# Cross-attention and mixture of experts on one core: expert tiles of 128 tokens in place of 256, down projection three tiles behind, unordered scatters

## What was changed

A tile has 128 rows, so the most tiles there can be is 71. All four hidden chunks of a tile go through one bank at a time (tiles alternate between two), one silu, one product and one split do a whole tile. The down projection of tile j-3 follows the gates of tile j, with its expert number loaded again. There are four buffers of hidden values and four of weighed results. Each of the 15 groups of padding rows has its own 128 rows in `ys`, so no two scatters write the same row and none waits for another. Seven spare tiles of padding stand behind the regions. Padding rows are made later, in memory that has come free.

```diff
+YR = 4
+LAG = 3
-TW = 256
+TW = P
...
-        slots = nc.dram_tensor("slots", [DUMP + TW, RW], F32, kind="Internal").ap()
-        ys = nc.dram_tensor("ys", [2 * T + TW, P], F32, kind="Internal").ap()
+        slots = nc.dram_tensor("slots", [DUMP + (E - 1) * TW, RW], F32, kind="Internal").ap()
+        ys = nc.dram_tensor("ys", [2 * T + (2 * E - 1) * TW, P], F32, kind="Internal").ap()
...
         def padding(queue, experts):

+            queue.wait_ge(s_padr, 1)
             queue.wait_ge(s_tab, 1)
             for e in experts:
                 r = queue.value_load(padi[0:1, e:e + 1], min_val=0, max_val=DUMP - TW)
-                queue.dma_start(slots[bass.ds(r, TW), :].rearrange("(h p) c -> p h c", p=P), pad[:]).then_inc(s_padw, 16)
+                queue.dma_start(slots[bass.ds(r, TW), :], pad_rows[e]).then_inc(s_padw, 16)
...
+            pool.wait_ge(s_wsc, 24)
+            pool.memset(stage[:], 0.0).then_inc(s_zero, 1)
+            pool.wait_ge(s_kv, NG)
+            pool.memset(ctxT[:], 0.0).then_inc(s_zero, 1)
+            pool.wait_ge(s_zero, 4)
+            for i in range(2 * E - 1):
+                ins = pool.tensor_scalar(pad_rows[i][:, P:P + 1].bitcast(I32), tokf[:, 0:1], 2.0 * T + i * TW, None, ALU.add)
+            ins.then_inc(s_padr, 1)
+            pool.wait_ge(s_padr, 1)
+            pool.dma_start(slots[DUMP:DUMP + (E - 1) * TW, :].rearrange("(n p) c -> p n c", p=P),
+                           stage[:, 0:(E - 1) * RW].rearrange("p (n c) -> p n c", c=RW)).then_inc(s_dump, 16)
...
-            def add(j, ring, par, before):
-
-                pool.wait_ge(s_yw, j + 1)
-                if not (isinstance(before, int) and before == 0):
-                    settle(pool, s_add[(ring - 1) % XR], before, s_spare_pool)
-                for h in range(2):
-                    pool.indirect_dma_start(
-                        out=ys[:, :],
-                        out_offset=bass.IndirectOffsetOnAxis(ap=xt[:, ring, h, P:P + 1].bitcast(I32), axis=0),
-                        in_=yw[:, par, h, :], in_offset=None).then_inc(s_add[ring], 16)
+            def add(j, ring, y):
+
+                settle(pool, s_yw, j + 1, s_spare_pool)
+                pool.indirect_dma_start(
+                    out=ys[:, :], out_offset=bass.IndirectOffsetOnAxis(ap=xt[:, ring, P:P + 1].bitcast(I32), axis=0),
+                    in_=yw[:, y, :], in_offset=None).then_inc(s_add[ring], 16)

             for j in range(XR):
-                add(j, j, j % 2, 32 if j else 0)
+                add(j, j, j % YR)
...
                 pe.wait_ge(s_xt[ring], count)
                 after(pe, s_th, j - 1)
                 after(pe, s_tl, j - 1)
-                bank = M0 if par == 0 else M1
-                for k in range(2):
-                    mm = pe.transpose(bank[:, k * P:k * P + P], xt[:, ring, k, 0:P], identf[:])
-                mm.then_inc(s_tT, 1)
-
-            def gate_up(j, e, hf, par):
-                n = j * 2 + hf
-                for (ps, wh, wl, free, done) in ((S[:, hf, :], wgh, wgl, s_sg, s_g), (S[:, 2 + hf, :], wuh, wul, s_h, s_u)):
-                    after(pe, free, n - 1)
-                    for c in range(2):
-                        col = (2 * hf + c) * P
-                        dst = ps[:, c * TW:c * TW + TW]
-                        w_h = wh[:, bass.ds(e, 1), col:col + P].rearrange("p a m -> p (a m)")
-                        w_l = wl[:, bass.ds(e, 1), col:col + P].rearrange("p a m -> p (a m)")
+                pe.transpose((M0 if par == 0 else M1)[:, 0:P], xt[:, ring, 0:P], identf[:]).then_inc(s_tT, 1)
+
+            def gate_up(j, e, par):
+                pe.wait_ge(s_th, j + 1)
+                pe.wait_ge(s_tl, j + 1)
+                for (ps, wh, wl, free, done) in ((S[:, par, :], wgh, wgl, s_sg, s_g), (S[:, 2 + par, :], wuh, wul, s_h, s_u)):
+                    after(pe, free, j - 1)
+                    for c in range(FC):
+                        dst = ps[:, c * P:c * P + P]
+                        w_h = wh[:, bass.ds(e, 1), c * P:c * P + P].rearrange("p a m -> p (a m)")
+                        w_l = wl[:, bass.ds(e, 1), c * P:c * P + P].rearrange("p a m -> p (a m)")
                         pe.matmul(dst, w_h, xth[:, par], start=True, stop=False)
                         pe.matmul(dst, w_h, xtl[:, par], start=False, stop=False)
                         mm = pe.matmul(dst, w_l, xth[:, par], start=False, stop=True)
                     mm.then_inc(done, 1)

-            def down(j, par, e):
-                pe.wait_ge(s_hl, j * 2 + 2)
+            def down(j, ring, e):
+
+                pe.wait_ge(s_hl, j + 1)
                 after(pe, s_yw, j - 1)
-
-
                 for c in range(FC):
                     w_h, w_l = (t[:, bass.ds(e, 1), c, :].rearrange("p a d -> p (a d)") for t in (wdh, wdl))
                     for k, (h, w) in enumerate(((hidh, w_h), (hidl, w_h), (hidh, w_l))):
-                        for th in range(2):
-                            mm = pe.matmul(PT[:, par, th * P:th * P + P], h[:, 2 * par + c // 2, c % 2, th * P:th * P + P], w,
-                                           start=(c + k + th == 0), stop=(c == FC - 1 and k == 2), skip_group_check=True)
+                        mm = pe.matmul(PT[:, ring % 2, 0:P], h[:, ring % 4, c, :], w,
+                                       start=(c + k == 0), stop=(c == FC - 1 and k == 2))
                 mm.then_inc(s_y, 1)

             def expert(j):
                 return pe.value_load(eidi[0:1, bass.ds(j, 1)], min_val=0, max_val=E - 1)

-            def tile(j, r, c1, e, e_last, more=False):
-
-                par = r % 2
-                pe.wait_ge(s_th, j + 1)
-                pe.wait_ge(s_tl, j + 1)
-                gate_up(j, e, 0, par)
+            def tile(j, r, c1, first=False):
+
+                gate_up(j, expert(j), r % 2)
                 if c1 is not None:
-                    turn_tile(j + 1, (r + 1) % XR, 1 - par, c1)
-                e_next = expert(j + 1) if more else None
-                gate_up(j, e, 1, par)
-                if e_last is not None:
-                    down(j - 1, 1 - par, e_last)
-                return e_next
+                    turn_tile(j + 1, (r + 1) % XR, (r + 1) % 2, c1)
+                if not first:
+                    down(j - LAG, (r - LAG) % XR, expert(j - LAG))

             turn_tile(0, 0, 0, 16)
-            e, e_last = expert(0), None
             for j in range(XR):
-                e, e_last = tile(j, j, 16 if j < XR - 1 else 32, e, e_last, more=j < XR - 1), e
+                tile(j, j, 16 if j < XR - 1 else 32, first=j < LAG)
             with pe.Fori(1, NT // XR) as h:
-                e, e_last = expert(h * XR), expert(h * XR - 1)
                 for r in range(XR):
-                    e, e_last = tile(h * XR + r, r, h * 16 + (16 if r < XR - 1 else 32), e, e_last, more=r < XR - 1), e
-            e, e_last = expert(NT // XR * XR), expert(NT // XR * XR - 1)
+                    tile(h * XR + r, r, h * 16 + (16 if r < XR - 1 else 32))
             for j in range(NT // XR * XR, NT):
-                e, e_last = tile(j, j % XR, 16 * ((j + 1) // XR + 1) if j < NT - 1 else None, e, e_last, more=j < NT - 1), e
-            down(NT - 1, (NT - 1) % 2, e_last)
+                tile(j, j % XR, 16 * ((j + 1) // XR + 1) if j < NT - 1 else None)
+            for j in range(NT - LAG, NT):
+                down(j, j % XR, expert(j))
...
             def tile_high(j, par):
                 act.wait_ge(s_tT, j + 1)
-                after(act, s_u, j * 2 - 2)
-                act.activation(xth[:, par], (M0 if par == 0 else M1)[:, 0:TW], ACT.Identity).then_inc(s_th, 1)
-
-            def silu(j, hf):
-                act.wait_ge(s_g, j * 2 + (hf + 1))
-                after(act, s_h, j * 2 + (hf - 1))
-                act.activation(sg[:, hf, :], S[:, hf, :], ACT.Silu, scale=1.0 / WSCALE).then_inc(s_sg, 1)
-
-            def hidden_high(j, hf, par):
-                act.wait_ge(s_h, j * 2 + (hf + 1))
-                after(act, s_y, j - 1)
-                act.activation(hidh[:, 2 * par + hf], hid[:, 2 * par + hf], ACT.Identity).then_inc(s_hh, 1)
-
-            def weigh(j, ring, par, left):
+                after(act, s_u, j - 1)
+                act.activation(xth[:, par], (M0 if par == 0 else M1)[:, 0:P], ACT.Identity).then_inc(s_th, 1)
+
+            def silu(j, par):
+                act.wait_ge(s_g, j + 1)
+                after(act, s_h, j - 1)
+                act.activation(sg[:, par, :], S[:, par, :], ACT.Silu, scale=1.0 / WSCALE).then_inc(s_sg, 1)
+
+            def hidden_high(j, ring):
+                act.wait_ge(s_h, j + 1)
+                after(act, s_y, j - 3)
+                act.activation(hidh[:, ring % 4].rearrange("p c t -> p (c t)"), hid[:, ring % 4], ACT.Identity).then_inc(s_hh, 1)
+
+            def weigh(j, ring, left):

                 act.wait_ge(s_y, j + 1)
-                after(act, s_add[(ring - 2) % XR], left)
-                for h in range(2):
```

(163 more changed lines are left out.)

1 line of the change is left out of this document (removed).

## The program it belongs to

```python
def _moe_forward(x, gate_w, wg, wu, wd):          # 4096 tokens of 128, 8 experts of width 512, 2 per token
    logits = x_flat @ gate_w.T
    top_v, top_i = jax.lax.top_k(logits, 2)
    probs = jax.nn.softmax(top_v)
    combine = jnp.einsum('tk,tke->et', probs, jax.nn.one_hot(top_i, 8))
    for e in range(8):
        hidden = silu(x_flat @ wg[e].T) * (x_flat @ wu[e].T)
        out += combine[e][:, None] * (hidden @ wd[e].T)

x = x + cross_attention(layernorm(x), ctx_1024)   # 16 heads of 8, causal, 32 sequences of 128
x = x + _moe_forward(layernorm(x), gate_w, wg, wu, wd)
```

## Baseline

| | |
|---|---|
| median of 3 runs | 592.38 us (592.27 to 598.23) |
| span of the profiled execution | 589.4 us |
| busy: PE, weight load, DVE, ACT, POOL | 467.5, 348.7, 415.5, 355.8, 291.7 us |
| ACT per operation: silu (L841), high part of hidden (L846), copy of the tile (L836), weighing of 128 rows (L853) | 588, 630, 385, 354 ns |
| DVE per operation: product (L1178), low part of hidden (L1183), low part of the tile (L1173) | 688, 693, 419 ns |

### Its profile

One profiled execution on the slowest core, in us unless ns is written; L12 is line 12 of the kernel. 1 busy time (PEld: TensorE's weight loads), 2 busy tenths in 40 slices (PEclk: granted clock), 3 DMA queues, 4 the chain that ended last, 5 costly groups with the idle time before them and its releaser, 6 DMA issues.

```text
span 589.4 us, 16092 instructions
## 1 busy us (share of the span) xinstructions
PE 467.5 (79%) x4563; PEld 348.7 (59%) x4596; DVE 415.5 (70%) x1221; ACT 355.8 (60%) x670; POOL 291.7 (49%) x526
## 2 busy tenths in 40 slices
PE   0797895999999999999999621399898999999600
PEld 0444442566666666666666411298787897889500
DVE  5987672778888888888888636267666666666425
ACT  1345372777788888888887503266766776776500
POOL 7466446113566666666666685024445444445410
PEclk9989797999999999999999855599999999999855
DMA  9312522111111111111111001412122212211069
GB/s 249 99 62 71 204 73 68 30 29 30 48 48 48 46 46 46 46 46 46 46 46 40 24 19 55 119 35 62 55 57 69 59 56 65 60 55 43 29 165 276
DMA packets 61688, 40.85 MB, mean 69 GB/s; under 512 B 23280, under 2 KB 56944, under 8 KB 61520
## 3 DMA queue, kind: packets, MB, share of 16 engines
q1 hardware_dynamic: 53136, 25.10, 16.2%
q0 software_dynamic: 5696, 13.64, 6.9%
q10 hardware_dynamic: 2816, 1.59, 1.0%
HBM read 21.00 MB, written 12.75 MB: 57 GB/s over the span
## 4 chain that ended last, share of the span: by engine, by line
PE 49%; DVE 15%; issue 11%; DMA 11%; POOL 6%; ACT 3%; SPq 2%; ACTq 1%; DVEq 1%; POOLq 0%
PE PT L575 7%; DVE negm L985 7%; DMA ys<-qc 7%; PE S L532 4%; PE PT L697 4%; PE S L531 4%; PE S L564 4%; PE S L683 4%; PE S L685 3%; PE S L684 3%; PE M L558 2%; DMA kc<-ys 2%; POOL slots L422 2%; PE S L497 2%; POOL ys L441 2%
## 5 line engine op out<-in xcount | busy, mean ns | idle before, releaser
L441 POOL DMA_INDIRECT ys<-qc x78 | 79.5, 1019 | 118.9 <-DMA ys<-qc 79.7
L784 ACT ACTIVATE prT<-PT 128x512 f16<-128x512 f32 x128 | 76.3, 597 | 46.7 <-PE PT L575 39.6
L985 DVE TENSOR_REDUCE negm<-S 128x8 f32<-128x1024 f32 x64 | 78.2, 1222 | 17.4 <-PE S L532 16.9
L422 POOL DMA_INDIRECT slots<-rows,posi x64 | 63.1, 986 | 53.0 <-DVE posi L1083 38.0
L1183 DVE TENSOR_TENSOR pr<-prT,pr 128x512 f16<-128x512 f32 x78 | 54.0, 693 | 41.1 <-ACT pr L846 41.1
L575 PE MATMUL PT<-identf,pr 128*128 128x128 f32 x512 | 79.4, 278 | 0.1
L846 ACT ACTIVATE pr<-prT 128x512 f16<-128x512 f32 x78 | 49.1, 630 | 45.6 <-DVE prT L1178 44.6
L806 ACT ACTIVATE pr<-S 128x1024 f32<-128x1024 f32 x64 | 65.5, 1023 | 8.7 <-PE S L564 8.6
L1178 DVE SCALAR_TENSOR_TENSOR prT<-S,qc 128x512 f32<-128x512 f32 x78 | 53.7, 688 | 18.2 <-ACT qc L841 14.0
L697 PE MATMUL PT<-kc,pr 128*128 x936 | 59.1, 220 | 2.7 <-DVE pr L1183 2.7
L575 PEld LDWEIGHTS PT<-identf,pr 128*128 128x128 f32 x512 | 57.2, 143 | 1.8 <-ACT pr L806 0.8
(11 more groups left out here) (181 smaller groups left out, 1126.4 us busy)
## 6 DMA issues: line engine op xcount, KB each, us to landing
qc<-slots SPq DMA_DIRECT2D x39, 132.0 KB, 2.3
kexp<-kc SPq DMA_DIRECT2D x128, 32.0 KB, 1.9
kc<-ys SPq DMA_DIRECT2D x16, 256.0 KB, 4.7
xnT<-v SPq DMA_DIRECT2D x32, 72.0 KB, 1.9
x<-in_x SPq DMA_DIRECT2D x4, 512.0 KB, 6.9
ctxT<-in_ctxT SPq DMA_DIRECT2D x8, 256.0 KB, 3.5
stage<-in_wgT POOLq DMA_DIRECT2D x4, 512.0 KB, 4.4
stage<-in_wuT POOLq DMA_DIRECT2D x4, 512.0 KB, 4.7
```

The costliest lines, as they stand in the source:

```text
L422: pool.indirect_dma_start(out=slots[:, :], out_offset=bass.IndirectOffsetOnAxis(ap=posi[:, 1 - par, k, j:j + 1], axis=0), in_=rows[:, 1 - ...
L441: pool.indirect_dma_start(out=ys[:, :], out_offset=bass.IndirectOffsetOnAxis(ap=xt[:, ring, h, P:P + 1].bitcast(I32), axis=0), in_=yw[:, p ...
L784: act.activation(prh[:, g, 4 * k:4 * k + 4, :].rearrange("p h q -> p (h q)"), PT[:, k, :], ACT.Identity, scale=PSCALE).then_inc(s_pTa, 1)
L985: dve.tensor_reduce(negm[:, g, :], S[:, 2 * g:2 * g + 2, :].rearrange("p k (h c) -> p (k h) c", h=4), AX_X, ALU.max, negate=True).then_inc ...
```

## On the chip

Slower: a run takes 29.3% more time than it did.

The kernel after takes 770.17 us (765.52 to 771.74) against 595.31 us (592.27 to 603.32): a ratio of 1.293 with a 95% interval from 1.286 to 1.301. The profiled execution has a span of 768.9 us against 589.4.

What follows compares the result with a forecast made beforehand. TensorE was taken to bound the expert stage: 71 tiles of 3.0 us plus 7 for loop returns make 221 us against 175, 46 more, less 3 to 5 at the end; 634 us predicted, range 603 to 662.

Steps and rivals of the forecast that it cites:

- 46 us forecast for the stage: Expert stage: 71 tiles of 3.0 us take 214 us, seven loop returns add 7; 221 against 175 before, 46 us more.
- Products run at the pitch of the down products of before, 0.058 us, 2.2 us per tile.: TensorE, expert stage: 24 + 12 products of 128 columns, 0.06 us each, and a transpose take 2.2 us per tile.
- the forecast's 3.0: TensorE, expert stage: 2.2 us of products and transpose plus 0.8 us of number loads make a tile of 3.0 us.
- A load costs 0.4 us, two of them 0.8 us per tile.: TensorE's queue: expert numbers loaded before gates and down product cost an estimated 0.4 us each, as short products hide less.
- The gap of 0.64 us after a loop return: TensorE, kernel before: gap at an expert number's load just after a loop return, against 0.20 us behind wide products.
- With free loads, the way from the transpose to the next gates leaves 2.5 us per tile.: Expert stage: next tile's transpose, copy and subtraction, about 1.1 us, hidden by only 0.7 us: 2.5 us per tile, 185 us.
- Freeing the scatters gives little, as they are off the path.: GpSimd, expert stage: scatters fall from 4.5 us per tile to about 1.3 per small tile, but give little, being off the path.
- The shorter end gives 3 to 5 us back.: End of the kernel: smaller padding stores and a shorter tail give 3 to 5 us back.

## Review

### Why the prediction was wrong

The forecast was 634 us with a range of 603 to 662, and 770 was measured. The direction and the place (TensorE in the expert stage) were right; the size was a third of what came: 46 us forecast for the stage, 170 measured.

**The main cause.** TensorE's instruction queue (its sequencer), not its array, sets the tile after the change. Each tile of 128 tokens makes the queue work out 24 weight addresses from the tile's expert number and load that number twice. With the expert fixed, so that both fall away, the same 71 tiles took 185.1 us in place of 350.5 and the kernel 610.8 in place of 770.2. With the address arithmetic alone (642.1 us) the loop's tile took 3.34 us in place of 2.35, and each load on top of it costs 0.7 to 0.8 us (47 loads fewer saved 32.7 us), which makes the 4.83 us measured. Two loads without the arithmetic hid almost wholly (599.9 us in all): a tile took 2.68 us in the mean against 2.51 without them. The arithmetic and one load belonged to each tile before as well. A small tile with just these took 4.13 us, so I estimate that the queue needed about 4.1 us per tile before too, but it stood behind a tile of 4.3 us, most of it products 256 columns wide. The change nearly doubled the number of tiles and left the queue's work per tile as it was, plus a load.

Point by point:

- *Products run at the pitch of the down products of before, 0.058 us, 2.2 us per tile.* This step failed. The pitch holds for the array: with a fixed expert it was 0.055 us. But the sum had no term for the register instructions ahead of the products. The down products of before were a bad sample, since they run behind wide products, in whose shadow the queue had got ahead. In the kernel after three products with their two address computations take 0.24 us in place of 0.17. The trace of the kernel before lists these register instructions (8 per tile ahead of its down products, 312 in all), so the term could have been put in. The tile came out 1.8 us above the forecast's 3.0: about 1.0 is this missing term, 0.7 the price of the loads, and the rest the 2.35 us in place of 2.2.
- *A load costs 0.4 us, two of them 0.8 us per tile.* This term was little more than half the true size: 0.7 to 0.8 us each. The gap of 0.64 us after a loop return was the better reading, and even it was partly hidden. The premise that a load shows only as far as the queue isn't ahead was right: two loads without arithmetic cost 7 us over the whole stage. What failed was the belief that the queue would still be partly ahead. The Trainium skill, DMA: Bandwidth & Descriptors, section Latency and other measured facts, gives a floor of about 600 ns for a `tensor_load`; in this case's traces the instruction TENSOR_LOAD itself lasts 0.30 us in the median, and only with the register instruction and bounds check around it does a load come to 0.7 to 0.8 us. The measurement decides.
- *With free loads, the way from the transpose to the next gates leaves 2.5 us per tile.* Right: 2.35 us with the fixed expert.
- *Freeing the scatters gives little, as they are off the path.* They were off the path before, but barely, and no run frees them alone. In the kernel before ScalarE never waited for a scatter. But the forecast's own 4.5 us per tile for them is longer than its 4.32 for TensorE's tile (and the row that it names, 79.5 busy and 118.9 idle over 39 tiles, gives 5.1, with the wait for the first tile in it). With the expert fixed in tiles of 256 the stage stayed at 181.6 us, scatters 4.27 us apart went with a tile of 4.37, and ScalarE waited for them four times, 7.8 us in all. So several limits of nearly the same height stood there: TensorE, its alternation with ScalarE and VectorE, and the chain of scatters. The change lifted the last and raised the first.
- *The clock* was not in the forecast as a cost, and was none: 226 products in 30 us at 0.83 of the full clock, 225 at 0.93, and 3.34 us per tile with arithmetic only at 1.00. The Trainium skill, Advanced Engine Details and Errata, section Clock Domains, says that TensorE's sequencer runs at 1.2 GHz and does not stand behind the gate that lowers the array's clock, which fits these rows.
- *The shorter end gives 3 to 5 us back.* Right: 3.6 us.
- The first stage, 13 us longer in the profiled execution, was not forecast and can't be put down to the change: in five kernels with the same first stage it ended between 90.7 and 106.7 us.

### What to carry to other kernels

Before a tile is cut in half, count what the engine's queue does per tile and not per element: number loads, register arithmetic for each dynamic address, loop returns. It does not shrink with the tile, and busy times and waits show it only as "issue" once the work that hides it is gone. The list of the single line shows it beforehand: here the kernel before had TENSOR_LOAD and FUSED_REGOPS at the lines of the load and of the products. A fixed index in place of the loaded one measures it in one run. Carry a loaded number in a register rather than load it again, which took 33 us off the expert stage here. Letting more products share one computed address should help too, but was not tried.

Ask also what is won if the queue were free. Here, with the expert fixed, 71 small tiles took 185.1 us where 39 wide ones took 180.6: the change would have gained nothing even then, because the next tile's transpose, copy and subtraction stand behind the gates in each tile, and there are nearly twice as many tiles.

### What the runs showed of the hardware

- With two register instructions for the addresses of three products, a group of three took 0.24 us in place of 0.17, at granted clocks of 0.83 and of 1.00. The delay shows ahead of the group's first product (0.12 us behind its predecessor); the third, whose address is computed too, came 0.06 us behind the second.
- Weight load and matmul by themselves cost TensorE's queue so little that two number loads of 0.7 to 0.8 us and 37 products fitted into 2.35 us in half of the tiles.
- The same first stage ended at 106.7 us in one kernel and at 90.7 in another. VectorE's 28 normalising operations between 20 and 110 us took 24.2 us there and 17.1 here; single ones take 0.33 us at their shortest and up to 2.29 us. In the kernel after one such stretch (3.32 us for two, from 33.00) ended 0.1 us behind GpSimd's operations:

```profile
32.99 1.04 POOL L366 CAST wgh<-stage 128x1024 f16<-128x1024 f32 x1
33.00 3.32 DVE L935 TENSOR_SCALAR xn<-x,mv,rstd 128x128 f32<-128x128 f32 x2
34.11 2.12 POOL L368 TENSOR_TENSOR wgl<-stage,wgh 128x1024 f16<-128x1024 f32 x1
36.24 0.68 DVE L955 CAST qc<-S 128x512 f16<-128x512 f32 x1
```

  The Trainium skill, SBUF — State Buffer, section SBUF: two separate sides, describes a port pair that VectorE and GpSimd take for a whole instruction, the other being blocked; these rows agree, though no run here isolates it.
